# Inverse norms split over ScalarE and VectorE, key scaling on GpSimd, and new orders of work

### What does this kernel compute?

```python
def shift_tokens(t):
    a, s = jnp.split(t, 2, -1)
    s = jnp.pad(s, ((0, 0), (1, 0), (0, 0)))[:, :-1]
    return jnp.concatenate([a, s], -1)

def l2norm(t):
    return t / jnp.maximum(jnp.linalg.norm(t, axis=-1, keepdims=True), 1e-12)

def attn_layer(x, Wqkv, qs, ksc, Wo):          # 16 heads of 64
    q, k, v = jnp.split(x @ Wqkv, 3, -1)
    q = l2norm(q) * qs
    k = l2norm(k) * ksc
    q = q * cos * scale + rotate_half(q) * sin * scale
    k = k * cos * inv + rotate_half(k) * sin * inv
    return local_attention(q, k, v) @ Wo        # windows of 64, softmax(8 * q k), own and previous window

def ffn_layer(x, g, bln, W1, b1, W2, b2):       # hidden width 682
    mu = x.mean(-1, keepdims=True)
    var = ((x - mu) ** 2).mean(-1, keepdims=True)
    xn = (x - mu) / jnp.sqrt(var + 1e-05) * g + bln
    a, gate = jnp.split(xn @ W1 + b1, 2, -1)
    return a * jax.nn.gelu(gate, approximate=False) @ W2 + b2

for i in range(6):
    x = attn_layer(shift_tokens(x), ...) + x
    x = ffn_layer(shift_tokens(x), ...) + x
```

### What does the change do?

GpSimd's two powers a step are taken out. VectorE bounds the sums of squares ("clamp norms"), ScalarE takes a logarithm and an exponential with scale -0.5 ("root norms"), and VectorE refines that with one Newton step in three small operations ("refine norms"). ScalarE's function table is set by hand to one set for both functions, at the start and after each Gelu. Scaling the keys moves from VectorE to GpSimd. The queries' scales are written to a PSUM tile, from which VectorE makes the bias, and are copied to SBUF for ScalarE. The transfer that fetches the shifted rows, 127 of 512 bytes, becomes one of 112 rows and one of 15. All four lists are ordered anew, and in several places the work on pairs lags further behind.

```diff
+SHIFT = 112
+ROOT_SET = "natural_log_exp_and_others"
...
 BANK_USES = ("wo", "w2", "up", "qk", "v", "tr", "xt", "xnt", "gate")
 PAIR_WORK = ("mask", "invert", "low outputs", "exponentials", "move turned", "high outputs")
 PE_SLOTS = [
-    [("wo", 1, 2), ("up", 0, 3), ("turn probs", 0, 3), ("tr", 2, 1), ("qk", 5, 1)],
-    [("tr", 3, 1), ("up", 1, 3), ("turn probs", 0, 3), ("scores", 0, 1), ("weigh values", 0, 4), ("tr", 4, 1),
-     ("up", 2, 3), ("qk", 6, 1), ("w2", 0, 3), ("turn probs", 0, 2), ("scores", 0, 0), ("weigh values", 0, 3),
-     ("w2_last", 0, 3), ("v", 0, 1), ("qk", 7, 1), ("v", 1, 1), ("turn probs", 0, 1), ("weigh values", 0, 2)],
-    [("scores", 0, 0), ("wo", 2, 2)],
-    [("wo", 3, 2), ("tr", 5, 1), ("turn probs", 0, 2), ("weigh values", 0, 3), ("v", 2, 1), ("v", 3, 1), ("xt", 0, 0)],
-    [("weigh values", 0, 3), ("scores", 0, 1), ("tr", 6, 1), ("tr", 7, 1), ("qk", 0, 0), ("scores", 0, 0),
-     ("xnt", 0, 2), ("qk", 1, 0), ("turn probs", 0, 2), ("wo", 0, 1)],
-    [("qk", 2, 0), ("weigh values", 0, 3), ("scores", 0, 0), ("turn probs", 0, 2), ("tr", 0, 0), ("qk", 3, 0),
-     ("turn probs", 0, 1), ("gate", 0, 2), ("tr", 1, 0), ("weigh values", 0, 2), ("gate", 1, 2), ("gate", 2, 2)],
-    [("scores", 0, 0)],
-    [("qk", 4, 0), ("scores", 0, 0), ("weigh values", 0, 3)],
+    [("turn probs", 0, 4)],
+    [("gate", 2, 3), ("qk", 4, 1), ("wo", 1, 2), ("turn probs", 0, 4), ("scores", 0, 2), ("weigh values", 0, 5),
+     ("tr", 2, 1), ("up", 0, 3), ("qk", 5, 1), ("tr", 3, 1), ("up", 1, 3), ("turn probs", 0, 3), ("scores", 0, 1),
+     ("weigh values", 0, 4), ("tr", 4, 1), ("qk", 6, 1)],
+    [("v", 0, 1), ("up", 2, 3), ("qk", 7, 1)],
+    [("w2", 0, 3), ("weigh values", 0, 5), ("scores", 0, 2)],
+    [("turn probs", 0, 5), ("wo", 2, 2)],
+    [("w2_last", 0, 3), ("turn probs", 0, 5), ("weigh values", 0, 6), ("scores", 0, 3), ("v", 1, 1), ("wo", 3, 2),
+     ("v", 2, 1), ("tr", 5, 1), ("v", 3, 1), ("xt", 0, 0), ("tr", 6, 1), ("weigh values", 0, 5), ("scores", 0, 2),
+     ("turn probs", 0, 4), ("tr", 7, 1), ("qk", 0, 0), ("turn probs", 0, 3), ("scores", 0, 1),
+     ("weigh values", 0, 4), ("xnt", 0, 2), ("qk", 1, 0), ("wo", 0, 1), ("turn probs", 0, 2), ("weigh values", 0, 3),
+     ("scores", 0, 0), ("gate", 0, 2), ("tr", 0, 0), ("qk", 2, 0), ("gate", 1, 2)],
+    [("qk", 3, 0), ("tr", 1, 0), ("scores", 0, 0), ("weigh values", 0, 3)],
+    [],
 ]
 DVE_SLOTS = [
-    [("mask", 0, 1), ("low outputs", 0, 4), ("qk", 5, 1), ("low hidden", 0, 3)],
-    [("up", 1, 3), ("low outputs", 0, 4), ("invert", 0, 2), ("low hidden", 1, 3), ("up", 2, 3), ("mask", 0, 1),
-     ("low hidden", 2, 3)],
-    [("mask", 0, 1), ("invert", 0, 2), ("qk", 6, 1), ("add ffn", 0, 3), ("low outputs", 0, 4), ("invert", 0, 1),
-     ("qk", 7, 1)],
-    [("low outputs", 0, 4), ("mask", 0, 1), ("wo", 2, 2), ("wo", 3, 2)],
-    [("invert", 0, 2), ("row stats", 0, 2)],
-    [("low outputs", 0, 5), ("norm keys", 1, 1), ("xt", 0, 0), ("mask", 0, 2), ("norm rows", 0, 2),
-     ("low outputs", 0, 4), ("qk", 0, 0), ("invert", 0, 2), ("xnt", 0, 2), ("mask", 0, 1), ("qk", 1, 0),
-     ("wo", 0, 1), ("invert", 0, 1), ("low rows", 0, 2), ("qk", 2, 0), ("low outputs", 0, 3), ("qk", 3, 0),
-     ("gate", 0, 2), ("mask", 0, 0), ("gate", 1, 2)],
-    [("gate", 2, 2), ("low outputs", 0, 3), ("mask", 0, 0), ("invert", 0, 1), ("qk", 4, 0)],
-    [("invert", 0, 1), ("norm keys", 0, 0), ("wo", 1, 1), ("up", 0, 2)],
+    [("qk", 5, 1), ("mask", 0, 0), ("up", 1, 3), ("low hidden", 0, 3)],
+    [("invert", 0, 2), ("qk", 6, 1), ("low hidden", 1, 3), ("low outputs", 0, 4), ("up", 2, 3), ("qk", 7, 1),
+     ("low hidden", 2, 3), ("clamp norms", 1, 1), ("invert", 0, 1), ("mask", 0, 0), ("low outputs", 0, 3)],
+    [],
+    [("add ffn", 0, 3)],
+    [("low outputs", 0, 5)],
+    [("wo", 2, 2), ("mask", 0, 3), ("wo", 3, 2), ("refine norms", 1, 1), ("invert", 0, 4), ("scale queries", 1, 1),
+     ("row stats", 0, 2), ("xt", 0, 0), ("low outputs", 0, 5), ("invert", 0, 3), ("mask", 0, 2), ("norm rows", 0, 2),
+     ("qk", 0, 0), ("invert", 0, 2), ("low outputs", 0, 4), ("xnt", 0, 2), ("mask", 0, 1), ("low rows", 0, 2),
+     ("wo", 0, 1), ("qk", 1, 0), ("invert", 0, 1), ("gate", 0, 2)],
+    [],
+    [("low outputs", 0, 5), ("mask", 0, 2), ("qk", 2, 0), ("gate", 1, 2), ("qk", 3, 0), ("low outputs", 0, 4),
+     ("clamp norms", 0, 0), ("invert", 0, 2), ("mask", 0, 1), ("refine norms", 0, 0), ("gate", 2, 2), ("qk", 4, 0),
+     ("invert", 0, 1), ("wo", 1, 1), ("mask", 0, 0), ("scale queries", 0, 0), ("up", 0, 2), ("low outputs", 0, 3)],
 ]
 ACT_SLOTS = [
     [],
-    [("move turned", 0, 5), ("high outputs", 0, 6), ("exponentials", 0, 4), ("qk", 4, 1), ("exponentials", 0, 3),
-     ("gelu", 0, 3), ("move turned", 0, 4), ("tr", 2, 1), ("up", 0, 3), ("high outputs", 0, 5), ("qk", 5, 1),
-     ("tr", 3, 1), ("exponentials", 0, 2), ("high outputs", 0, 4), ("move turned", 0, 3), ("tr", 4, 1), ("up", 1, 3),
-     ("qk", 6, 1), ("up", 2, 3), ("exponentials", 0, 1), ("move turned", 0, 2), ("exponentials", 0, 0), ("v", 0, 1),
-     ("high outputs", 0, 3), ("qk", 7, 1), ("move turned", 0, 1), ("high outputs", 0, 2), ("v", 1, 1)],
-    [("tr", 5, 1)],
-    [("exponentials", 0, 1), ("v", 2, 1), ("high outputs", 0, 3), ("move turned", 0, 2), ("v", 3, 1), ("xt", 0, 0),
-     ("tr", 6, 1), ("high outputs", 0, 2), ("tr", 7, 1)],
-    [("qk", 0, 0), ("exponentials", 0, 1), ("move turned", 0, 2), ("qk", 1, 0), ("xnt", 0, 2),
-     ("exponentials", 0, 0), ("qk", 2, 0), ("high outputs", 0, 2), ("move turned", 0, 1)],
-    [("tr", 0, 0), ("qk", 3, 0), ("tr", 1, 0)],
+    [("move turned", 0, 6), ("exponentials", 0, 4), ("qk", 3, 1), ("high outputs", 0, 6), ("move turned", 0, 5),
+     ("tr", 1, 1), ("root norms", 0, 1), ("qk", 4, 1), ("exponentials", 0, 3), ("gelu", 0, 3), ("tr", 2, 1),
+     ("move turned", 0, 4), ("high outputs", 0, 5), ("qk", 5, 1), ("up", 0, 3), ("tr", 3, 1), ("exponentials", 0, 2),
+     ("tr", 4, 1), ("qk", 6, 1), ("up", 1, 3), ("v", 0, 1), ("high outputs", 0, 4), ("move turned", 0, 3)],
     [],
+    [("exponentials", 0, 3), ("qk", 7, 1), ("up", 2, 3), ("root norms", 1, 1), ("move turned", 0, 4),
+     ("high outputs", 0, 5), ("exponentials", 0, 2), ("high outputs", 0, 4)],
+    [("v", 1, 1)],
+    [("move turned", 0, 5), ("exponentials", 0, 3), ("v", 2, 1), ("tr", 5, 1), ("v", 3, 1), ("xt", 0, 0),
+     ("tr", 6, 1), ("high outputs", 0, 5), ("move turned", 0, 4), ("tr", 7, 1), ("qk", 0, 0), ("exponentials", 0, 2),
+     ("high outputs", 0, 4), ("move turned", 0, 3), ("xnt", 0, 2), ("qk", 1, 0), ("high outputs", 0, 3)],
+    [("exponentials", 0, 2), ("tr", 0, 0), ("qk", 2, 0)],
     [],
 ]
 POOL_SLOTS = [
     [],
-    [],
-    [((20, 21), 3, 0), ((13, 14), 2, 0), ("rotate", 5, 1), ("normalise", 0, 2), ("rotate", 6, 1),
-     ("normalise", 0, 1), ("rotate", 7, 1), ("inverse norms", 1, 1), ("normalise", 0, 0),
-     ("inverse deviation", 0, 2), ((21, 22), 3, 0), ((14, 15), 2, 0), ((0, 1), 0, 0), ("rope tables", 0, 0),
-     ((6, 7), 1, 0), ((15, 16), 2, 0), ((22, 23), 3, 0)],
-    [("rotate", 0, 0), ((7, 8), 1, 0)],
-    [("normalise", 0, 1), ((8, 9), 1, 0), ("rotate", 1, 0), ("normalise", 0, 0), ("rotate", 2, 0), ((16, 17), 2, 0),
-     ((1, 2), 0, 0), ((9, 10), 1, 0), ("rotate", 3, 0)],
-    [],
-    [("inverse norms", 0, 0), ("normalise", 0, 1), ("normalise", 0, 0), ("rotate", 4, 0), ((10, 11), 1, 0),
-     ((2, 3), 0, 0)],
-    [((23, 24), 3, 0), ((17, 18), 2, 0), ((11, 12), 1, 0), ((24, 25), 3, 0), ((18, 19), 2, 0), ((19, 20), 2, 0),
-     ((3, 4), 0, 0), ("normalise", 0, 0), ((12, 13), 1, 0), ((4, 5), 0, 0), ((5, 6), 0, 0)],
+    [("rotate", 5, 1), ((17, 18), 3, 0), ((3, 4), 1, 0), ((18, 19), 3, 0)],
+    [((11, 12), 2, 0), ("rotate", 6, 1), ((12, 13), 2, 0)],
+    [((4, 5), 1, 0)],
+    [("normalise", 0, 5), ("rotate", 7, 1), ("normalise", 0, 4), ((19, 20), 3, 0), ((20, 21), 3, 0), ((5, 6), 1, 0),
+     ("rope tables", 0, 0), ("norm keys", 1, 1), ("normalise", 0, 3), ("inverse deviation", 0, 2),
+     ("normalise", 0, 2), ((21, 22), 3, 0), ((6, 7), 1, 0), ("normalise", 0, 1), ("rotate", 0, 0), ((22, 23), 3, 0),
+     ((13, 14), 2, 0), ((0, 1), 0, 0), ((7, 8), 1, 0)],
+    [("rotate", 1, 0), ((14, 15), 2, 0), ((8, 9), 1, 0), ("normalise", 0, 1), ((23, 24), 3, 0), ("rotate", 2, 0),
+     ("rotate", 3, 0), ("normalise", 0, 0), ("norm keys", 0, 0)],
+    [((1, 2), 0, 0), ((15, 16), 2, 0), ("rotate", 4, 0), ("normalise", 0, 0), ((24, 25), 3, 0), ((9, 10), 1, 0)],
+    [((16, 17), 2, 0), ((2, 3), 0, 0), ((10, 11), 1, 0)],
...
 
-        def mask_and_max(g, p, r):
+        def mask_and_max(g, p, r, m):
...
+            dve.wait_ge(scale_kept, 2 * m + (1 if p < 4 else 2))
+            ve.scalar_tensor_tensor(out=nbias[:, r, :], in0=mx[:, r, :], scalar=-1.0, in1=ps_qsc[:, p, :],
                                     op0=ALU.mult, op1=ALU.mult).then_inc(bias_ready, 1)
 
...
                 if t == 0 and which == 0 and (idx >= 4 or later(m)):
```

(103 more changed lines are left out.)

### Where does the old version spend its time?

How to read it: one execution, slowest core, us unless ns; L and a number is a source line. 1 busy time by engine, 2 the same in 40 slices (tenths; PEclk the granted TensorE clock), 3 DMA queues, 4 the chain that set the end, 5 groups by cost and what they waited for, 6 DMA issues and landing times. The chain is left out here.

```text
span 3704.6 us, 94033 instructions
## 1 busy us (share of the span) xinstructions
PE 3310.7 (89%) x30208; PEld 2810.1 (76%) x30208; DVE 2821.8 (76%) x8838; ACT 2414.4 (65%) x6736; POOL 2278.0 (61%) x1931
## 2 busy tenths in 40 slices
PE   7994899989999899999999999999989999859978
PEld 5773788877888787877778877878777877747768
DVE  6993778787878777787878787878777877758954
ACT  6882667666666666666666666666666666638942
POOL 5764655587555876556875568755687655437520
PEclk9997999999999999999999999999999999979999
DMA  2101000011000111001110001100011000011000
GB/s 67 49 24 34 19 21 10 24 42 48 12 19 10 49 39 28 13 16 34 44 34 14 18 26 49 32 19 9 27 43 44 15 16 16 8 53 30 13 5 20
DMA packets 51208, 101.16 MB, mean 27 GB/s; under 512 B 7728, under 2 KB 16128, under 8 KB 50816
## 3 DMA queue, kind: packets, MB, share of 16 engines
q1 hardware_dynamic: 38928, 58.90, 5.6%
q0 software_dynamic: 12144, 40.66, 4.0%
HBM read 54.46 MB, written 4.19 MB: 16 GB/s over the span
## 5 line engine op out<-in xcount | busy, mean ns | idle before, releaser
L650 ACT ACTIVATE probs<-probs,nbias,qsc 128x128 f32<-128x128 f32 x1536 | 739.7, 484 | 84.7 <-DVE nbias L451 83.0
L813 POOL TENSOR_TENSOR qk_tok<-qk_tok,rot_tmp 128x512 f32<-128x512 f32 x384 | 526.9, 1372 | 339.3 <-DVE rot_tmp L498 332.4
L806 POOL TENSOR_TENSOR probs<-probs,rinv 128x512 f32<-128x512 f32 x384 | 435.4, 1135 | 471.7 <-DVE rinv L436 469.6
L247 PE MATMUL ps_mm<-wh,xth 128*128 128x512 f32 x1152 | 494.6, 429 | 103.0 <-DVE y L472 78.8
L824 POOL TENSOR_TENSOR rn<-ssc,minus_half 128x32 f32<-128x32 f32 x96 | 523.5, 5453 | 8.7 <-POOL ssc L820 1.5
L249 PE MATMUL ps_mm<-wh,xtl 128*128 128x512 f32 x1152 | 464.4, 403 | 0.0
L248 PE MATMUL ps_mm<-wl,xth 128*128 128x512 f32 x1152 | 463.6, 402 | 0.0
L670 ACT ACTIVATE squares<-ps_mm 128x512 f32<-128x512 f32 x384 | 229.9, 599 | 278.1 <-PE ps_mm L249 196.7
L446 DVE CUSTOM_DVE_ANT_0 probs<-ps_sim,mask 128x128 f32<-128x128 f32 x1536 | 350.5, 282 | 64.4 <-PE ps_sim L399 64.2
L492 DVE TENSOR_TENSOR qk_tok<-ps_mm,rope 128x512 f32<-128x512 f32 x384 | 264.3, 688 | 119.6 <-ACT squares L670 118.2
L247 PEld LDWEIGHTS ps_mm<-wh,xth 128*128 128x128 f32 x1152 | 222.9, 193 | 166.3 <-DVE y L472 90.1
(11 more groups left out here) (259 smaller groups left out, 10019.6 us busy)
## 6 DMA issues: line engine op xcount, KB each, us to landing
raw<-in_stack_w POOLq DMA_DIRECT2D x98, 256.0 KB, 3.0
v_mixed<-v SPq DMA_DIRECT2D x192, 128.0 KB, 2.3
ycur<-y SPq DMA_DIRECT2D x48, 256.0 KB, 2.3
raw<-in_stack_w POOLq DMA_DIRECT2D x33, 228.0 KB, 2.8
a_raw<-in_stack_w POOLq DMA_DIRECT2D x16, 256.0 KB, 3.0
shifted<-y SPq DMA_DIRECT2D x48, 63.5 KB
c_raw_int<-in_ffn_w POOLq DMA_DIRECT2D x9, 256.0 KB, 3.0
y<-in_x SPq DMA_DIRECT2D x8, 256.0 KB, 2.7
```

The costliest lines, as they stand in the source:

```text
L247: pe.matmul(out, lhs_h, rhs_h, start=start, stop=False, **kw)
L650: mm = sc.activation(probs[:, r % 2, c, :], probs[:, r % 2, c, :], ACT.Exp, bias=nbias[:, r, c:c + 1], scale=qsc[:, p, c:c + 1], accum_out ...
L806: gp.tensor_tensor(probs[:, r % 2], probs[:, r % 2], rinv[:, r, :].unsqueeze(2).broadcast_to([P, BLOCKS, P]), ALU.mult).then_inc(normed, 1)
L813: gp.tensor_tensor(qk_tok[:, which, t, :], qk_tok[:, which, t, :], rot_tmp[:], ALU.add).then_inc(qk_rotated, 1)
```

### How long did it take before?

| What | Value |
|---|---|
| median of 3 runs | 3707.76 us |
| the profiled execution | 3706.57 us |
| its span in the trace | 3704.6 us |
| PE busy | 3310.7 us, 89% |
| DVE busy | 2821.8 us, 76% |
| ACT busy | 2414.4 us, 65% |
| POOL busy | 2278.0 us, 61% |
| mean granted TensorE clock | 0.967 |

### What was expected?

TensorE was taken to set the pace of the stack's 48 steps. Gains of 1.25 + 0.5 + 0.5, 2.2 us a step or 108 us, less a third, about 70 us, gave 3637 us, 8 times in 10 between 3565 and 3705.

### Did it help?

Run time went down by 5.8%.

The kernel with the change takes 3494.6 us (median of 4 runs, 3492.9 to 3499.0) against 3708.5 us for the one before: a ratio of 0.942 (95% interval 0.941 to 0.944), 214 us less.

The account below looks back on a forecast made before the run.

Parts of the forecast that it names:

- the right two waits: TensorE's waits before weighing values, 2.1 us a step, and for VectorE to add the output projection, 1.6 us a step.
- The transfer, forecast at 1 to 1.5 us a step: Shifted rows in two transfers, with refinement and query scales filling part of the flight: 1 to 1.5 us a step won.
- the whole prize: In the stack's 48 steps, only TensorE's idle time can be won: 4 to 5 us a step, some 200 us.
- the 1 us forecast for half of them: In steps with weight reloads, about half, TensorE loses 2 to 3 us more than elsewhere; perhaps 1 us returns.
- GpSimd's relief: GpSimd loses two powers and takes the keys, ending about 5 us a step lighter; off the path in plain steps.
- The other wait: TensorE's 1.6 us a step for VectorE to add the output projection; reached earlier in the new order, 0.5 us won.
- The third that was taken off the sum: Deduction from 108 us to about 70 us, as four lists move at once and some new wait is likely.
- The rival's separate table loads: Logarithm and exponential need four more 1.28 us loads a step; turned keys late, 3800 us; slower given 0.15.

### Why was the prediction wrong in size and right in direction?

The forecast was 3637 us, between 3565 and 3705; the change took the kernel from 3708 to 3495 us. It said rightly that TensorE sets the pace of the 48 steps, and it named the right two waits. The main cause of the gain is in two parts. With nothing but the shifted rows fetched in two transfers instead of one the kernel took 3591 us, 118 us less. The other 96 us are the new orders, which pay only together with the new arithmetic of the norms: the new arithmetic and the two transfers in the old orders took 3590 us, no less than the transfers alone, and the whole change 3495 us. The split depends on where one starts: with a single transfer put back into the kernel after, it took 3569 us, so there the transfer is worth 75 us.

In what follows a plain step is one without weight reloads and with TensorE at 2.4 GHz throughout. It took 58.5 us before and 55.6 after.

**The transfer, forecast at 1 to 1.5 us a step, was the term most undersized, and its mechanism was only half right.** The chain was read rightly: VectorE waits 2.08 us for the rows, the low outputs stand behind that wait, and TensorE waits 2.06 us for them. But the forecast expected the gain from work put in front of the wait. Such work doesn't make the rows come sooner: with the new arithmetic in front of the wait but a single transfer, in the old orders, VectorE's wait fell to 1.7 us and TensorE's stayed at 2.1. What counted is the flight. In the trace before, 127 packets of 512 bytes went one by one, every 24 ns, for 3.1 us; after, 112 of them were gone in 0.4 us and the other 15 in a second burst. From the first issue to VectorE's first work on the rows it took 5.0 us before and 2.7 after. With the transfers alone VectorE's wait went wholly and TensorE's with it; the plain step fell from 58.5 to 56.3 us, 2.2 us and not 1.25, and in 41 steps in the middle of the stack the stretches with TensorE at 1.2 GHz fell from 26 to 14. That the 127 rows used one engine could have been suspected from the trace before: 22 GB/s for 3.1 us, where two transfers of 128 KB from the same queue, in packets of 2 KB, had reached 274 GB/s some 2 us earlier. The Trainium skill says it too ("DMA: Bandwidth & Descriptors", how many engines: 127 partitions go on one), and the traces agree.

**Not only TensorE's idle time could be won; the clock was left out of the sum.** The forecast put the whole prize at TensorE's idle time, some 200 us. Of the 211 us between the two profiled runs, 146 are idle time of TensorE and 65 are its busy time (3310.7 against 3245.5 us). It was busy at 1.2 GHz for 178 us before and 91 after; half of the difference, an estimated 44 us, is what the clock gave back. Some 20 us more are a plain step's busy time, 0.4 us shorter, whose cause was not looked for.

In the 41 middle steps before, TensorE was granted 1.2 GHz for 89 us, in 26 stretches; a step without reloads but with one such stretch took 60.0 us and not 58.5. At 1.5 us each that is an estimated 39 us of the 188 that these steps lost. 24 of the 26 stretches begin within 1.7 us of the end of a wait of 2.0 to 2.7 us of TensorE; these steps have 58 waits of over 1.9 us, so not every one is followed by one. With the two transfers alone there were 18 such waits and 14 stretches, with the new arithmetic added in the old orders 5 and 5, and in the kernel after, where TensorE never stood longer than 0.9 us, neither. With two powers added to the new kernel, whose results nothing reads, TensorE waited up to 3.5 us twice a step, and 300 us of these 41 steps were at 1.2 GHz. An idle microsecond of TensorE was thus worth more than itself. The Trainium skill ("TensorE: Matmul & The Clock Gate", Part 1) describes a clock that idleness throttles to 1.2 GHz and activity releases; the stretches here agree with it.

**The steps with reloads gave back far more than the 1 us forecast for half of them, 24 us in all.** The forecast compared TensorE's busy time in windows of 64 us, which cut across steps. From Gelu to Gelu the step with most reloading took 66.3 us before, 7.8 us more than a plain one, and 56.7 us after, 1.0 us more. Over the 40 steps from the first Gelu on, the excess above plain steps fell from 77 us to 9. The 39 us of the clock lie within these 68 and do not come on top. In the old orders the transfers and the new arithmetic together brought the step with most reloading only to 61.4 us; the rest came with the orders.

**GpSimd's relief was judged by the wrong measure.** It was larger than forecast, 8.5 us a plain step (32.4 us busy before, 23.9 after) and not 5, in part as a scaling of keys took 1.05 us there and not 1.4. The forecast called it off the path in plain steps, and in the old orders that was so: with the new arithmetic alone the kernel took 3718 us, 9 more than before. The rows fit keys that are turned later, as TensorE then stood 1.1 us a step before scores; this was not tested by itself. But in the new orders the relief is a condition. With the old norms back in them the kernel took 4126 us, and with two spare powers of about 5.5 us added, that nothing waits for, 3942 us. There TensorE waits for a 1.03 us normalisation that stands behind the power, on an engine busy for 383 of 600 us. What the new orders need is not free time on GpSimd but a list without a long block in front of work that TensorE waits for.

**The rest.** The other wait, for the output projection's sum, was forecast to shrink by 0.5 us a step; it was 17.5 us in 640, 1.6 a step, and went entirely from the list. The orders alone did not do that: with the new arithmetic in the old orders it was gone as well, but waits of 1.1, 0.5 and 0.5 us a step stood in its place. The third that was taken off the sum, 0.75 us a step, was for new waits that would come with four lists moved at once, and they came: 0.9 us for a move of turned keys or queries and 0.2 us for hidden values. So this term was right in kind and nearly in size. For a plain step the waits that went are 2.0 and 1.4 us and those that came 1.1 us, net 2.3 of the 2.4 us of idle time that it lost. The rival's separate table loads didn't come: there are two loads of 1.28 us a step as before, since one table set holds both functions.

What stays open: the old norms were put into the new orders by hand. A list ordered for them might do far better than 4126 us, so that figure tells that these orders don't bear the powers, not what the best orders with powers could reach. In the same way the new arithmetic was put into the old orders by hand, in one placement, and its gain of nothing holds for that one. Which of the moves in the four lists matter is not shown. Scaling keys on GpSimd, the query scales in PSUM and the roots were not tried one by one.

### What carries over to other kernels?

Look at a small transfer that an engine waits for by its rate and by how its packets lie in time. Packets that follow one another singly fit a transfer on one DMA engine; fetching 112 rows and the odd 15 in a second transfer brought them some 2 us sooner here. Work put in front of a wait brings nothing forward that stands behind it. On engines that work off a list in order, free time is no measure of slack: ask what stands behind the longest single instruction, and judge new arithmetic only together with the orders that it allows. When a wait is gone from the list, look for what came in its place. Measure steps by an instruction that occurs once in each, and add to a wait of TensorE what the clock loses after it.

### What did the runs show of the hardware?

- A transfer of 127 rows of 512 bytes took 3.1 us, in single packets at 22 GB/s; 112 such rows took 0.4 us at up to 265 GB/s. The second issue cost the queue of transfers 0.88 us, and the 15 rows landed 2.0 us after it.
- VectorE's bias operation took 158 ns on average with its scale in PSUM, against 231 ns with it in SBUF. The place of the scale does that and not GpSimd's powers: with spare powers added and the scale in PSUM it took 157 to 160 ns each time, and with the scale in SBUF, in the kernel before, 165 ns on average during a power. Its long cases there, up to 1311 ns, overlap other tensor operations of GpSimd.
- VectorE's split of the hidden values, which reads two operands from SBUF, went from 758 to 1207 ns on average. In the kernel after, the 8 of 33 with none of GpSimd's other tensor operations beside them took 678 to 684 ns, and the 25 with one averaged 1376 ns. The kernels in the new orders average 1187 to 1224 ns here, those in the old ones 723 to 934: the new orders put this work where GpSimd works too.
